# First-layer expert biases: from a matmul per tile to a row gathered per token

## The chip, the cores and the metric

One core of one Trainium2 chip runs the kernel. Its engines work side by side, each through its own queue of instructions in order, and wait for one another by semaphores: PE (matrix products), DVE (vector), ACT (scalar functions), POOL (GpSimd) and SP, which only issues transfers. The metric is the device time of one execution in microseconds (us). Before the change it is 154.29 us, the median of 3 runs (154.11 to 154.49).

## The reference

512 tokens of 128 features go through two graph layers and two expert layers:

```
x = x + gnn0(layernorm(x))            # 8-head masked attention
x = x + ffn0(layernorm(x))            # one expert of 8 per token (this change)
x = x + gnn1(layernorm(x))            # masked attention on cosines of keys and queries
x = x + ffn1(layernorm(x))            # two experts of 8 per token, all 8 computed
```

The layer of this change, for all tokens at once:

```
H = gelu(xn @ W1 + b1)                # 512 x 512
probs = softmax(H @ Wg + bg)          # 8 gates
e = argmax(probs)
ffn0 = probs[e] * (H @ Wd[e] + bd[e]) # bd is 8 x 128
```

## The kernel before, in words

The 512 tokens are four tiles of 128 (t = 0 to 3), two halves of two tiles each (hf = 0, 1). Every large matrix is split by rounding into a high and a low part, and a product is three matmuls: high by high, high by low, low by high. The splitting of weights is POOL's and ACT's work, that of activations ACT's and DVE's. The weights come in 24 chunks of 128x512: 0 to 7 are the experts of the first layer, 8 to 23 those of the second, two to an expert. `split(c)` (lines 455 to 465) makes POOL's part of a chunk. From chunk 13 on ACT copies the high part (`high_part`) and POOL makes the low one, in two subtractions of 128x256 that follow each other without a wait.

All eight experts of the first layer are computed for every token. A tile's products stand in two banks of four experts (half = 0, 1). PE starts each bank with the biases: `expert_bias` (line 1530) multiplies a 128x128 matrix `sel` (ones in rows 0 and 32) by `bd_st`, which holds the biases' high part in row 0 and the low part in row 32, 128x512 at a time, with the accumulation open. The products of H with the experts' weights are added on top (`experts_by_part` for tiles 0 and 2, `experts_tile` for 1 and 3, `last_experts` for the second half of tile 3 in two pieces of 128x256).

`bd_st` comes about so: SP loads the 8 x 128 biases into 64 partitions (line 405, tile `part`), ACT rounds them (line 703), POOL subtracts (line 524), DVE zeroes the rows below (line 900), and SP copies `sel` out of another constant (line 412).

DVE combines: `combine(t, half)` (line 1079) adds four products to the row of x, each times its gate, with one instruction per expert (line 1075; one operand in PSUM, one in SBUF) and a wait between them. The gate of an expert not chosen is zero. The gate is `oh` (one at the token's expert) times `prec`, the reciprocal of the softmax's sum, which is the chosen probability, since the largest logit is subtracted first. The expert's number is in `topi`, made by `top_numbers` (line 1022), which also raises the semaphore `tops_read`, once for each half of the tokens.

The order of the work is written out by hand on every engine. The part that matters:

- PE: `experts_by_part(0, 0)`, `experts_tile(1)` with `rows_back(1)` and `first_hidden(1)` woven in, `experts_by_part(2, 1)` with `features_back(0)`, `keys_queries(0)`, `logits(1)`, `features_back(1)` and `logits_back(1)`, `experts_tile(3)`, `last_experts` 0 and 1 with `features_back(2)`, then the second graph layer. `features_back(t)` (line 1604) waits until both halves of tile t are combined, and transposes its rows; what follows in the queue waits with it.
- DVE: `first_rows_low(1)`, `first_gates(0)`, `combine` of tile 0, the low parts of H for the second half (`hidden_low(1, c)`, line 977, for which tile 2's products wait), `rows_statistics(0)`, `combine` of tile 1, the second half's logits and gates, `combine` of tiles 2 and 3 with statistics and the keys' bounds (`bound`, line 1093) between.
- POOL: splits of chunks 8 to 20, then the powers of -0.5 that the normalisations need (`power`, `norms`) with the splits of chunks 21 to 23 between them, then the rows of the second graph layer (`centred_rows`, `x3_whole`), then the sums of the last layer (`add_part`).

In the second expert layer DVE makes low parts (lines 1210, 1212) and then the gates (`routing`). PE turns these (`weights_turned`, line 1802), ACT copies them, and SP spreads them over the partitions by transfers for which DVE's line 1248 waits.

Of the kernel before, what the change touches and what calls it, by code (L numbers as in the profile page):

```python
# [10 lines left out]
ALU = mybir.AluOpType  # L11
# [28 lines left out]
def _place(table, sizes):  # L40
    at = 0
    for name, size in sizes:
# [7 lines left out]
                         ("wv", 2 * P)])  # L50
N_LATE = _place(LATE, [("wo", D), ("w1", HID), ("wg0", KT * E), ("wkq", 2 * D), ("wg1", E), ("b2T", E), ("sum8", E), ("bg0", 1),
                       ("sel", P)])
ROWS = {}
# [39 lines left out]
LAST_BANK = 3  # L93
CENTRED = 3
KQ_BANK = [5, 4]
PV2_BANK = [0, 0, 1, 6]
# [6 lines left out]
def build(nc, x, adj, early, late, rows, ones, bd, chunks, out):  # L103
# [16 lines left out]
    with ExitStack() as ctx:  # L120
# [21 lines left out]
        rows_sb = sb("rows_sb", [P, N_ROWS])  # L142
        bd_st = sb("bd_st", [P, E * D], F32R)
        adj_at = place()
# [9 lines left out]
        identb = sb("identb", [P, P], BF16)  # L154
        sel = sb("sel", [P, P], F32R)
        msgT = sb("msgT", [P, N])
# [28 lines left out]
        part = sb("part", [P, 2, N])  # L185
        bd_sb = part[0:2 * BLOCK, :, :].rearrange("p a b -> p (a b)")
        idle = sb("idle", [P, P], BF16)
# [76 lines left out]
        def tok(t):  # L264
# [6 lines left out]
        names = """ld_x ld_base ld_all ld_keys ld_wv ld_late ld_rows ld_ones ones_made ones_first st_out mask_made msg_made identb_made  # L271
            sel_made ln1 ln2 ln4 fr pr_mm pr_hi pr_lo v_mm v_made v_biased xT1_tr xT1 mt_tr mt_made sa
            rowmax negm_made nm_tr nm_in sb_mm exp1 pv1 o_copied o_tr o_normed at_tr at_copied op_mm x1_made
# [4 lines left out]
            part_made acc_made fin_tr out_made power_in power_out split w1_made chain_v pool_chain  # L278
            zeroed zeroed_k zeroed_w wg_made wg1_made bd_hi bd_made ld_bd lg1_copied lg1_tr
            fs_made centred x3_ss x3_whole lg0_copied lg0_tr warmed w_hi_a xbo_made centre_made wkq_mm wkq_made  # L280
# [7 lines left out]
        spread_of = {e: (i, b - a) for i, (a, b) in enumerate(WB_LOADS) for e in range(a, b)}  # L288
        w_rows = nc.dram_tensor("w_rows", (E, N), F32, kind="Internal").ap()
        ld_chunks = [sem(f"ld_chunks{i}") for i in range(len(LOADS))]  # L290

# [73 lines left out]
        def _(sp):  # L365
# [37 lines left out]
            for c in range(4, 8):  # L403
                load_chunk(sp, c)
            sp.dma_start(bd_sb, bd.partition_broadcast(2 * BLOCK)).then_inc(S["ld_bd"], 16)
            for c in range(8, SLOTS):
# [3 lines left out]
            load_chunk(sp, SLOTS)  # L410
            sp.wait_ge(S["ld_late"], 16)
            sp.dma_start(sel[:, :].bitcast(F32), l_("sel")).then_inc(S["sel_made"], 16)

# [18 lines left out]
        def _(pool):  # L432
# [80 lines left out]
            for c in range(WD_CHUNKS):  # L513
# [6 lines left out]
                                    ALU.add).then_inc(S["xbo_made"], 1)  # L520
            low = slice(BLOCK, 2 * BLOCK)
            pool.wait_ge(S["bd_hi"], 1)
            pool.wait_ge(S["xbo_made"], 1)
            nc.gpsimd.tensor_tensor(bd_st[low, :], bd_sb[low, :], bd_st[low, :], ALU.subtract)\
                .then_inc(S["bd_made"], 1)
            pool.wait_ge(S["bd_made"], 1)
            wg = l_("wg0").rearrange("p (k e) -> p k e", k=KT)
# [11 lines left out]
            pool.wait_ge(S["ln2"], 4)  # L539
            for c in range(14, 21):  # L540
                split(c)
            power("f0")
            split(21)
            split(22)
            power("f1")
            norms(0)
            split(23)
            norms(1)

            def centred_rows(t):  # L550
# [8 lines left out]
            power("f3")  # L559
            norms(3)  # L560
            power("ln4a")
            power("ln4b")
            power("ln4c")
            pool.wait_ge(S["ln4"], CENTRED)
            for t in range(CENTRED):
                nc.gpsimd.tensor_scalar(x3[:, t, :], x3[:, t, :], mv[:, t, 0:1], None, ALU.add)\
                    .then_inc(S["x3_whole"], 1)
            for e in range(1, E - 2):
                add_part(e)

        @block.scalar
        def _(act):
# [114 lines left out]
            for k in range(2, STEPS):  # L687
                if k == 5:
                    outputs_copy(0, 1)
                if k == 6:  # L690
                    attended_copy(0)
                    act.wait_ge(S["wkq_mm"], 1)
                    nc.scalar.copy(l_("wkq"), ps[:, 7, 2 * P:4 * P]).then_inc(S["wkq_made"], 1)
                if k == 2:
                    mask_copy(1, slice(2, T))
                exponentials(2 * k)
                if k + 1 < STEPS:
                    max_into_queries(k + 1)
                if k == 3:
                    outputs_copy(0, 0)  # L700
                if k == 4:
                    act.wait_ge(S["ld_bd"], 16)
                    nc.scalar.copy(bd_st[0:2 * BLOCK, :], bd_sb).then_inc(S["bd_hi"], 1)
                exponentials(2 * k + 1)
# [3 lines left out]
            nc.scalar.activation(warm[:, :], warm[:, :], ACT.Gelu).then_inc(S["warmed"], 1)  # L708
            act.wait_ge(S["bd_made"], 1)
            hidden_first(0, 0)  # L710
# [150 lines left out]
        def _(dve):  # L861
# [37 lines left out]
            nc.vector.memset(idle[:, :], 0.0).then_inc(S["zeroed_w"], 1)  # L899
            nc.vector.memset(bd_st[2 * BLOCK:P, :].bitcast(F32), 0.0).then_inc(S["zeroed_w"], 1)  # L900
            def normalise_rows(src, dst, tiles, name, done):
# [168 lines left out]
            def add_expert(t, half, i):  # L1070

                bank, e = TILE_BANK[t] + half, half * EH + i
                if t == T - 1 and e >= E - 2:
# [225 lines left out]
        def _(pe):  # L1299
# [253 lines left out]

            def last_experts(i, after):
# [5 lines left out]
                cols = half_cols(i)  # L1560
                mm(ps[:, bank, front], sel[:, :], bd_st[:, EH * D + 2 * P * i:EH * D + 2 * P * (i + 1)], True, False)
                for k in range(KT):
                    c = 2 * k + 1
                    last = three_terms(ps[:, bank, front], h_hi[:, k, tok(t)], h_lo[:, k, tok(t)],
                                       w_hi[:, c, cols], w_lo[:, c, cols], False, k == KT - 1)
                    if k == KT - 1:
# [5 lines left out]
            def experts_by_part(t, hf, after):  # L1572

                bank = TILE_BANK[t]
                if hf == 0:
                    pe.wait_ge(S["split"], WD_CHUNKS)
                    pe.wait_ge(S["sel_made"], 16)
                    pe.wait_ge(S["bd_made"], 1)
# [3 lines left out]
                for half in range(2):  # L1582
                    expert_bias(t, half)

# [7 lines left out]
                for k in range(KT):  # L1592
                    pe.wait_ge(S["h0_hi"], KT * hf + k + 1)
                    for half in range(2):
                        for w in (w_hi, w_lo):
                            mm(ps[:, bank + half, :], h_hi[:, k, tok(t)], w[:, 2 * k + half, :], False, False)
                    if k:
# [239 lines left out]
def _layout(inputs):  # L1837
# [14 lines left out]
    for h in range(2):  # L1852
# [9 lines left out]
    bv[:, ONES_COL] = 1.0  # L1862
    sel = np.zeros((P, P), f)
    sel[0] = sel[BLOCK] = 1.0

    sum8 = np.zeros((P, E), f)
# [28 lines left out]
        "bg0": bg0,  # L1895
        "sel": sel,
    }
# [5 lines left out]
    for h in range(4, H):  # L1903
# [10 lines left out]
        "ones": ones.reshape(BLOCK, (H - 4) * N),  # L1914
        "bd": g["L0_ffn_bd"].reshape(-1),
        "chunks": np.concatenate([wd, w12], axis=0),
# [18 lines left out]
```

## Time and profile before

| | us |
|---|---|
| median of 3 runs | 154.29 |
| the profiled execution | 153.97 |
| its span, first to last instruction | 152.2 |

| engine | busy us | share of the span |
|---|---|---|
| PE matmul | 143.4 | 94% |
| DVE | 113.9 | 75% |
| ACT | 94.2 | 62% |
| POOL | 88.5 | 58% |

TensorE's granted clock was 0.995 of full speed over the span. The first table says that 1.77 us of the profiled execution lie outside the span. The second is an average over stages: which engine holds the others up has to be read stage by stage, from who waits for whom.

### The profile page before, as it was taken

How to read it: one execution, taken by the hardware profiler on the slowest of the kernel's cores; microseconds unless marked ns; L12 is line 12 of the kernel's file. 1: busy time of each engine (PE TensorE's matmuls, PEld its weight loads, DVE VectorE, ACT ScalarE, POOL GpSimd, SP SyncE). 2: the span in 40 equal slices, each digit the busy share in tenths (PEclk: the TensorE clock that was granted, in tenths of full speed). 3: DMA queues.
4: the chain of work that ended last, by engine and by line, in shares of the span. 5: the costliest groups of instructions: out<-in, count | busy, mean ns of one | idle time of the engine just before them, and what ended most of it. 6: DMA issues, size and time to landing. Idle time of an engine off the chain costs nothing.

```text
span 152.2 us, 2663 instructions
## 1 busy us (share of the span) xinstructions
PE 143.4 (94%) x846; PEld 107.8 (71%) x846; DVE 113.9 (75%) x327; ACT 94.2 (62%) x189; POOL 88.5 (58%) x124
## 2 busy tenths in 40 slices
PE   7698899999999999999899999989999999999991
PEld 2246576557786678887678987767878888888880
DVE  3779899768564269669978972625996999999973
ACT  3267769358689976179334367659895865775600
POOL 8779999999987999799477452350000033033030
PEclk9999999999999999999999999999999999999998
DMA  4997748992001776000000000000002690000002
GB/s 163 335 277 197 164 94 277 328 298 76 4 2 22 267 249 227 0 0 0 2 4 0 0 0 4 0 0 0 0 6 72 184 277 26 0 0 0 4 0 69
DMA packets 8093, 13.81 MB, mean 91 GB/s; under 512 B 1224, under 2 KB 2248, under 8 KB 8016
## 3 DMA queue, kind: packets, MB, share of 16 engines
q1 hardware_dynamic: 7392, 13.06, 28.1%
q0 software_dynamic: 288, 0.30, 0.9%
q10 hardware_dynamic: 400, 0.30, 0.7%
q8 instruction: 7, 0.11, 0.3%
q14 instruction: 6, 0.05, 0.1%
HBM read 11.86 MB, written 0.28 MB: 80 GB/s over the span
## 4 chain that ended last, share of the span: by engine, by line
PE 70%; DVE 15%; issue 5%; DMA 4%; ACT 2%; POOL 1%; POOLq 1%; DVEq 0%; SPq 0%
PE ps L1301 65%; DMA q_st<-h_lo 2%; DVE x L1075 2%; DMA x_sb<-in_x 2%; DVE w_hi L1212 1%; DVE ps L928 1%; PE ps L1367 1%; POOL root L452 1%; DVE part L1248 1%; ACT big L836 1%; POOLq L120 1%; DVE h_lo L977 1%; DVE x L1257 1%; DVE h_lo L1212 1%; DVE xn L896 1%
## 5 line engine op out<-in xcount | busy, mean ns | idle before, releaser
L486 POOL TENSOR_TENSOR o_sb<-o_sb,part 128x512 f32<-128x512 f32 x5 | 6.9, 1382 | 38.1 <-DVE part L1248 32.5
L928 DVE CUSTOM_DVE_ANT_0 ps<-ps,mask 128x512 f32<-128x512 f32 x32 | 22.1, 702 | 5.0 <-PE ps L1301 4.8
L836 ACT ACTIVATE big<-ps,early_sb 128x512 f32<-128x512 f32 x32 | 20.7, 682 | 8.1 <-PE ps L1301 8.1
L616 ACT ACTIVATE big<-ps 128x1024 f32<-128x1024 f32 x16 | 16.4, 1027 | 6.3 <-PE ps L1301 6.0
L1301 PE MATMUL ps<-q_st,k_st 128*128 128x256 f32 x64 | 18.3, 374 | 0.0
L1301 PE MATMUL ps<-k_st,q_st 96*128 96x512 f32 x32 | 14.2, 454 | 1.5 <-DVE mx L928 1.1
L1301 PE MATMUL ps<-maskT,identb 128*128 128x512 bf16 (+3 forms) x42 | 15.0, 357 | 0.0
L1301 PE MATMUL ps<-w_hi,h_hi 128*128 128x512 f32 (+1 forms) x36 | 14.1, 392 | 0.0
L1301 PE MATMUL ps<-w_lo,h_hi 128*128 128x512 f32 (+1 forms) x36 | 13.2, 368 | 0.0
L1212 DVE TENSOR_TENSOR h_lo<-big,h_hi 128x512 fp32r<-128x512 f32 x16 | 12.5, 811 | 0.9 <-ACT h_hi L844 0.6
L1301 PEld LDWEIGHTS ps<-q_st,k_st 128*128 128x128 f32 x64 | 12.5, 195 | 0.9
L1212 DVE TENSOR_TENSOR w_hi<-big,w_hi 128x512 fp32r<-128x512 f32 x16 | 12.4, 810 | 0.5 <-ACT w_hi L844 0.2
L1301 PE MATMUL ps<-w_hi,h_lo 128*128 128x512 f32 (+1 forms) x36 | 12.0, 374 | 0.5 <-DVE h_lo L977 0.5
L1075 DVE SCALAR_TENSOR_TENSOR x<-ps,gate,x 128x128 f32<-128x128 f32 x32 | 11.2, 350 | 1.0
L452 POOL TENSOR_TENSOR root<-base,minus_half 128x1 f32<-128x1 f32 (+2 forms) x10 | 6.4, 650 | 9.2 <-DVE base L1180 5.3
L463 POOL TENSOR_TENSOR w_lo<-w_raw,w_hi 128x256 fp32r<-128x256 f32 x12 | 8.9, 742 | 1.0
L464 POOL TENSOR_TENSOR w_lo<-w_raw,w_hi 128x256 fp32r<-128x256 f32 x12 | 9.0, 750 | 0.0
L1301 PEld LDWEIGHTS ps<-k_st,q_st 96*128 96x128 f32 x32 | 5.9, 188 | 4.3 <-issue 2.0
L1301 PEld LDWEIGHTS ps<-w_hi,h_lo 128*128 128x128 f32 x36 | 6.6, 188 | 2.0 <-DVE h_lo L977 0.9
L1301 PE MATMUL ps<-big,v_sb 128*32 128x256 f32 x128 | 7.9, 383 | 0.0
L495 POOL TENSOR_SCALAR mask<-adj_sb 128x512 bf16<-128x512 int32 x4 | 7.7, 1929 | 0.3
L460 POOL TENSOR_SCALAR w_hi<-w_raw 128x512 fp32r<-128x512 f32 x12 | 7.9, 655 | 0.0
(261 smaller groups left out, 392.1 us busy)
## 6 DMA issues: line engine op xcount, KB each, us to landing
w_raw<-in_chunks SPq DMA_DIRECT2D x12, 256.0 KB, 6.4
w_raw<-w_rows SPq DMA_DIRECT2D x8, 256.0 KB, 4.5
adj_sb<-in_adj SPq DMA_DIRECT2D x4, 256.0 KB, 5.0
k_raw<-in_chunks SPq DMA_DIRECT2D x4, 256.0 KB, 3.4
big<-in_chunks SPq DMA_DIRECT2D x4, 256.0 KB, 3.6
late_sb<-in_late SPq DMA_DIRECT2D x1, 540.5 KB, 5.7
q_raw<-in_chunks SPq DMA_DIRECT2D x2, 256.0 KB, 5.4
early_sb<-in_early SPq DMA_DIRECT2D x1, 387.0 KB, 3.9
```

Source lines behind the costliest of these rows:

```text
L452: nc.gpsimd.tensor_tensor(root[:, a:b], base[:, a:b], minus_half[:, 0:b - a], ALU.pow)\
L460: then(nc.gpsimd.tensor_scalar(hi, raw, 1.0, 0.0, ALU.mult, ALU.add))
L463: nc.gpsimd.tensor_tensor(lo[:, half_cols(0)], raw[:, half_cols(0)], hi[:, half_cols(0)], ALU.subtract)
L464: nc.gpsimd.tensor_tensor(lo[:, half_cols(1)], raw[:, half_cols(1)], hi[:, half_cols(1)], ALU.subtract)\
L486: nc.gpsimd.tensor_tensor(acc[:, :], acc[:, :], part[:, e % 2, :], ALU.add).then_inc(S["acc_made"], 1)
L495: nc.gpsimd.tensor_scalar(mask[:, t, :], adj_sb[:, t, :], 0.0, MASKED, ALU.is_equal, ALU.mult)\
L616: nc.scalar.activation(big[:, 2 * h:2 * h + 2, :], ps[:, b:b + 2, :], ACT.Exp, scale=DH ** -0.5)\
L836: nc.scalar.activation(whole[:, c, :], ps[:, (c + 1) % 4, :], ACT.Gelu, bias=e_("fb1", i, E * KT)).then_inc(S["h_act"], 1)
L928: nc.vector.tensor_tensor_reduce(out=ps[:, n % 2, :], in0=ps[:, n % 2, :], in1=mask[:, t, :], scale=1.0, scalar=-3e38, op0=ALU.add, op1=AL ...
L1075: return nc.vector.scalar_tensor_tensor(out=x2[:, t, :], in0=ps[:, bank, i * D:(i + 1) * D], scalar=gate[:, t, e:e + 1], in1=(x1 if e == 0 ...
L1212: nc.vector.tensor_tensor(low[:, c, :], whole[:, c, :], high[:, c, :], ALU.subtract)\
L1301: return nc.tensor.matmul(out_, lhsT, rhs, start=start, stop=stop, skip_group_check=True)
```

## The change

The bias matmuls go, with all that prepared them. In their place each token fetches the bias row of its own expert from HBM: one indirect DMA per tile, issued by POOL, with the expert's number as the index. DVE then adds the row, times `prec`, as the last step of the tile's second half. `hidden_low(1, 0)` moves in front of `combine(0, 1)`. On POOL the splits of chunks 19 to 23 move behind the norms and powers of the second graph layer: no splits are queued among the fetches of tiles 0 and 1, nor among those of tiles 2 and 3 and the norms around them.

```diff
@@ SP
-            sp.dma_start(bd_sb, bd.partition_broadcast(2 * BLOCK)).then_inc(S["ld_bd"], 16)
...
-            sp.wait_ge(S["ld_late"], 16)
-            sp.dma_start(sel[:, :].bitcast(F32), l_("sel")).then_inc(S["sel_made"], 16)
@@ POOL
-            nc.gpsimd.tensor_tensor(bd_st[low, :], bd_sb[low, :], bd_st[low, :], ALU.subtract)\
-                .then_inc(S["bd_made"], 1)
...
             pool.wait_ge(S["ln2"], 4)
-            for c in range(14, 21):
+            split(14)
+            def bias_row(t):
+                pool.wait_ge(S["tops_read"], t // 2 + 1)
+                nc.gpsimd.indirect_dma_start(
+                    out=bd_row[:, t, :], out_offset=None, in_=bd,
+                    in_offset=bass.IndirectOffsetOnAxis(ap=topi[:, t, 0:1], axis=0)).then_inc(bias_there[t], 16)
+            bias_row(0)
+            bias_row(1)
+            for c in range(15, 19):
                 split(c)
             power("f0")
-            split(21)
-            split(22)
             power("f1")
             norms(0)
-            split(23)
+            bias_row(2)
             norms(1)
+            bias_row(3)
...
             norms(3)
+            split(19)
+            split(20)
...
                     .then_inc(S["x3_whole"], 1)
+            for c in range(21, 24):
+                split(c)
@@ ACT
-                if k == 4:
-                    act.wait_ge(S["ld_bd"], 16)
-                    nc.scalar.copy(bd_st[0:2 * BLOCK, :], bd_sb).then_inc(S["bd_hi"], 1)
...
-            act.wait_ge(S["bd_made"], 1)
             hidden_first(0, 0)
@@ DVE
-            nc.vector.memset(bd_st[2 * BLOCK:P, :].bitcast(F32), 0.0).then_inc(S["zeroed_w"], 1)
...
+            def add_bias(t):
+                dve.wait_ge(bias_there[t], 16)
+                return nc.vector.scalar_tensor_tensor(out=x2[:, t, :], in0=bd_row[:, t, :], scalar=prec[:, t:t + 1],
+                                                      in1=x2[:, t, :], op0=ALU.mult, op1=ALU.add)
...
+                if (t, half) in BIASED:      # (0, 1), (1, 1), (2, 1), (3, 1)
+                    then(ins)
+                    ins = add_bias(t)
                 ins.then_inc(S["combined"], 1)
...
             combine(0, 0)
+            hidden_low(1, 0)
             combine(0, 1)
-            for c in range(KT):
+            for c in range(1, KT):
                 hidden_low(1, c)
@@ PE
-            def expert_bias(t, half):
-                mm(ps[:, TILE_BANK[t] + half, :], sel[:, :], bd_st[:, half * EH * D:(half + 1) * EH * D], True, False)
...
-                    expert_bias(t, half)
...
-                                           w_hi[:, c, :], w_lo[:, c, :], False, k == KT - 1)
+                                           w_hi[:, c, :], w_lo[:, c, :], k == 0, k == KT - 1)
```

## Rows read from the trace of the kernel before

**Rows 1.** Busy us by stretch: PE, PEld (weight loads), DVE, ACT, POOL; clock, DMA.

```profile
65.00:74.00 9.00, 8.52 (x44) 6.68 (x42) 7.54 (x19) 7.70 (x16) 8.16 (x12) 1.00 0.00 1
74.00:90.00 16.00, 16.00 (x98) 13.59 (x97) 13.57 (x56) 6.41 (x28) 9.71 (x16) 1.00 0.00 1
```

**Rows 2.** The chain of waits: start us, us on the chain, what.

```profile
78.70 0.11 PE ps L1610
...
85.07 0.11 PE ps L1610
...
88.84 0.11 PE ps L1610
```

**Rows 3.** Instructions on tile bd_st: ns min/median/max, first and last start us.

```profile
L1301 PE MATMUL ps<-bd_st,sel x9: 277/390/504, 53.9 to 85.4; 128*128 128x512 f32 x7, 128*128 128x256 f32 x2
```

**Rows 4.** Timeline of PE: start us, us, instruction; full and half-width bias.

```profile
62.80 0.39 PE L1301 MATMUL ps<-bd_st,sel 128*128 128x512 f32 x1
63.03 0.39 PE L1301 MATMUL ps<-w_hi,h_hi 128*128 128x512 f32 x1
...
83.62 0.28 PE L1301 MATMUL ps<-bd_st,sel 128*128 128x256 f32 x1
83.74 0.27 PE L1301 MATMUL ps<-w_hi,h_hi 128*128 128x256 f32 x1
```

**Rows 5.** Timeline of DVE, 66 to 90 us: gates, low parts, adds, kept rows.

```profile
66.31 0.61 DVE L1058 TENSOR_SCALAR logit<-prob 128x16 f32<-128x16 f32 x1
...
68.42 0.59 DVE L1065 TENSOR_TENSOR gate<-oh,prec 128x16 f32<-128x16 f32 x1
...
72.14 2.31 DVE L977 TENSOR_TENSOR h_lo<-part,h_hi 128x256 fp32r<-128x256 f32 x4
...
74.98 3.04 DVE L1075 SCALAR_TENSOR_TENSOR x<-ps,gate,x 128x128 f32<-128x128 f32 x8
...
80.95 0.17 DVE L1065 TENSOR_TENSOR gate<-oh,prec 128x16 f32<-128x16 f32 x1
...
82.78 1.50 DVE L1075 SCALAR_TENSOR_TENSOR x<-ps,gate,x 128x128 f32<-128x128 f32 x4
...
88.54 0.16 DVE L1098 SCALAR_TENSOR_TENSOR rs<-base,ss 128x2 f32<-128x2 f32 x1
...
89.25 0.29 DVE L1120 SCALAR_TENSOR_TENSOR xf<-f_sb,x 128x128 f32<-128x128 f32 x1
```

**Rows 6.** Line 977 (low parts of H), durations as in rows 3.

```profile
L977 DVE TENSOR_TENSOR h_lo<-part,h_hi x8: 408/425/1308, 52.1 to 74.0; 128x256 fp32r<-128x256 f32 x8
```

**Rows 7.** Timeline of POOL: splits, a norm, the rows x3.

```profile
63.35 0.73 POOL L463 TENSOR_TENSOR k_st<-k_raw,k_st 128x256 fp32r<-128x256 f32 x1 [0.72 <-DVE xn L896]
...
68.24 0.74 POOL L464 TENSOR_TENSOR q_st<-q_raw,q_st 128x256 fp32r<-128x256 f32 x1
...
80.62 0.70 POOL L471 TENSOR_TENSOR rs<-rs,minus_half 128x2 f32<-128x2 f32 x1 [1.24 <-DVE rs L1098]
...
99.36 1.81 POOL L566 TENSOR_SCALAR x<-x,mv 128x128 f32<-128x128 f32 x3
```

**Rows 8.** Line 332, transfers that POOL and others issue: ns of issue; us to landing.

```profile
L332 POOL DMA_DIRECT2D k_st<-h_hi x6: 484/486/764, 11.3 to 14.0; - x6
...
DMA to landing us min/median/max: 1.9/2.4/3.1
```

**Rows 9.** Timeline of ACT: the last gelu of the second half.

```profile
69.90 0.47 ACT L637 ACTIVATE part<-ps,early_sb 128x256 f32<-128x256 f32 x1
```

**Rows 10.** Timeline of all engines, 103 to 119 us: second expert layer.

```profile
103.81 0.43 DVE L1210 CAST h_hi<-big 128x512 fp32r<-128x512 f32 x1 [1.67 <-ACT big L836]
...
110.72 0.19 DVE L1236 TENSOR_TENSOR gate<-prob,oh 128x32 f32<-128x32 f32 x1
...
111.82 0.60 PE L1802 MATMUL ps<-early_sb,gate 128*8 128x128 f32 x4
...
118.18 0.75 DVE L1248 SCALAR_TENSOR_TENSOR o_sb<-ps,late_sb,w_raw 128x512 f32<-128x512 f32 x1 [1.62 <-DMA w_raw<-w_rows]
```

More of the change, by code:

```diff
@@ L50 @@
                          ("wv", 2 * P)])
-N_LATE = _place(LATE, [("wo", D), ("w1", HID), ("wg0", KT * E), ("wkq", 2 * D), ("wg1", E), ("b2T", E), ("sum8", E), ("bg0", 1),
-                       ("sel", P)])
+N_LATE = _place(LATE, [("wo", D), ("w1", HID), ("wg0", KT * E), ("wkq", 2 * D), ("wg1", E), ("b2T", E), ("sum8", E), ("bg0", 1)])
 ROWS = {}
@@ L94 @@
 CENTRED = 3
+BIASED = [(0, 1), (1, 1), (2, 1), (3, 1)]
 KQ_BANK = [5, 4]
@@ L142, in build @@
         rows_sb = sb("rows_sb", [P, N_ROWS])
-        bd_st = sb("bd_st", [P, E * D], F32R)
+        bd_row = sb("bd_row", [P, T, D])
         adj_at = place()
@@ L154, in build @@
         identb = sb("identb", [P, P], BF16)
-        sel = sb("sel", [P, P], F32R)
         msgT = sb("msgT", [P, N])
@@ L185, in build @@
         part = sb("part", [P, 2, N])
-        bd_sb = part[0:2 * BLOCK, :, :].rearrange("p a b -> p (a b)")
         idle = sb("idle", [P, P], BF16)
@@ L271, in build @@
         names = """ld_x ld_base ld_all ld_keys ld_wv ld_late ld_rows ld_ones ones_made ones_first st_out mask_made msg_made identb_made
-            sel_made ln1 ln2 ln4 fr pr_mm pr_hi pr_lo v_mm v_made v_biased xT1_tr xT1 mt_tr mt_made sa
+            ln1 ln2 ln4 fr pr_mm pr_hi pr_lo v_mm v_made v_biased xT1_tr xT1 mt_tr mt_made sa
             rowmax negm_made nm_tr nm_in sb_mm exp1 pv1 o_copied o_tr o_normed at_tr at_copied op_mm x1_made
@@ L278, in build @@
             part_made acc_made fin_tr out_made power_in power_out split w1_made chain_v pool_chain
-            zeroed zeroed_k zeroed_w wg_made wg1_made bd_hi bd_made ld_bd lg1_copied lg1_tr
+            zeroed zeroed_k zeroed_w wg_made wg1_made lg1_copied lg1_tr
             fs_made centred x3_ss x3_whole lg0_copied lg0_tr warmed w_hi_a xbo_made centre_made wkq_mm wkq_made
@@ L289, in build @@
         w_rows = nc.dram_tensor("w_rows", (E, N), F32, kind="Internal").ap()
+        bias_there = [sem(f"bias_there{t}") for t in range(T)]
         ld_chunks = [sem(f"ld_chunks{i}") for i in range(len(LOADS))]
@@ L520, in _ @@
                                     ALU.add).then_inc(S["xbo_made"], 1)
-            low = slice(BLOCK, 2 * BLOCK)
-            pool.wait_ge(S["bd_hi"], 1)
-            pool.wait_ge(S["xbo_made"], 1)
-            nc.gpsimd.tensor_tensor(bd_st[low, :], bd_sb[low, :], bd_st[low, :], ALU.subtract)\
-                .then_inc(S["bd_made"], 1)
-            pool.wait_ge(S["bd_made"], 1)
             wg = l_("wg0").rearrange("p (k e) -> p k e", k=KT)
@@ L1560, in last_experts @@
                 cols = half_cols(i)
-                mm(ps[:, bank, front], sel[:, :], bd_st[:, EH * D + 2 * P * i:EH * D + 2 * P * (i + 1)], True, False)
                 for k in range(KT):
@@ L1564, in last_experts @@
                     last = three_terms(ps[:, bank, front], h_hi[:, k, tok(t)], h_lo[:, k, tok(t)],
-                                       w_hi[:, c, cols], w_lo[:, c, cols], False, k == KT - 1)
+                                       w_hi[:, c, cols], w_lo[:, c, cols], k == 0, k == KT - 1)
                     if k == KT - 1:
@@ L1576, in experts_by_part @@
                     pe.wait_ge(S["split"], WD_CHUNKS)
-                    pe.wait_ge(S["sel_made"], 16)
-                    pe.wait_ge(S["bd_made"], 1)
                     pe.wait_ge(S["exp1"], 2 * STEPS)
@@ L1581, in experts_by_part @@
                     pe.wait_ge(S["h0_act"], 2 * KT)
-                for half in range(2):
-                    expert_bias(t, half)
                 def low(k):
@@ L1594, in experts_by_part @@
                     for half in range(2):
-                        for w in (w_hi, w_lo):
-                            mm(ps[:, bank + half, :], h_hi[:, k, tok(t)], w[:, 2 * k + half, :], False, False)
+                        mm(ps[:, bank + half, :], h_hi[:, k, tok(t)], w_hi[:, 2 * k + half, :], k == 0, False)
+                        mm(ps[:, bank + half, :], h_hi[:, k, tok(t)], w_lo[:, 2 * k + half, :], False, False)
                     if k:
@@ L1862, in _layout @@
     bv[:, ONES_COL] = 1.0
-    sel = np.zeros((P, P), f)
-    sel[0] = sel[BLOCK] = 1.0
     sum8 = np.zeros((P, E), f)
@@ L1895, in _layout @@
         "bg0": bg0,
-        "sel": sel,
     }
@@ L1914, in _layout @@
         "ones": ones.reshape(BLOCK, (H - 4) * N),
-        "bd": g["L0_ffn_bd"].reshape(-1),
+        "bd": g["L0_ffn_bd"],
         "chunks": np.concatenate([wd, w12], axis=0),
```

## The prediction

> **What bounds the kernel now.** I read the chain of waits first, then busy time by stretch, then the timelines of PE, DVE, POOL and ACT where the chain changes engine. The chain is PE's nearly throughout. It leaves PE once in the stage of this change: DVE's first low part of H for tile 2 (72.14 us, and the longest of its line, 1.31) [rows 5, 6] holds it until 73.45, and PE idles 9.00 - 8.52 = 0.48 us [rows 1]. From 74 to 90 us PE has no idle time, but DVE is 85% busy there (13.57 of 16) [rows 1], and three times PE's next step, features_back (78.70, 85.07, 88.84 us) [rows 2], is one that waits for DVE's adds. So PE bounds this stage with DVE close behind: work moved from PE to DVE gains only as far as DVE has room.
>
> **What goes from PE.** Nine bias matmuls, seven of 512 columns and two of 256 [rows 3]. Their durations overlap the next matmul; what they take of the queue is the distance to the next start, 63.03 - 62.80 = 0.23 us and 83.74 - 83.62 = 0.12 us [rows 4]. Sum: 7 x 0.23 + 2 x 0.12 = 1.85 us. By place: tile 0 0.46, tile 1 0.46, tile 2 0.46, tile 3 0.47.
>
> **What goes elsewhere.** POOL's subtraction, ACT's rounding, DVE's memset and two transfers go, all long before PE's first use of the biases at 53.9 us [rows 3]. I give these nothing: they lie beside PE's work on the first attention, and gone they cover nothing either.
>
> **What DVE gets.** Four adds of 128x128. No row has this operation; the nearest is line 1120, the same instruction with both operands in SBUF: 0.29 us [rows 5]. With the gap to the next, as the four adds of 1.50 us show (0.375 each) [rows 5], I take 0.34 us; bounds 0.29 and, if POOL holds it up as below, 0.34 + 0.74.
>
> **POOL holding DVE up.** The gate product of line 1065 took 0.59 us at 68.42 and 0.17 us at 80.95, same shape; the first ended (69.01) as POOL's split of 68.24 to 68.98 did [rows 5, 7]. The low part at 72.14 took 1.31 us where 0.42 is usual [rows 5, 6]. So DVE instructions that have both operands in SBUF (or one plain one, line 1058: 0.61 us [rows 5]) wait for the end of a running split, up to 0.74 us and at times for the next one too.
>
> The Trainium skill ("SBUF — State Buffer", section on who interferes with whom) says that a DVE operation with two SBUF inputs contends with GpSimd's reads, and that the second to issue blocks fully. The trace agrees, with the 0.59 against 0.17 us above. The rule speaks against this change: the adds that DVE does already have one operand in PSUM and by it never block, while the new ones can. By it the bias of tile 0 costs up to 0.74 us more than the 0.34; that those of tiles 1 to 3 meet no split leaves them alone.
>
> **Tile 0 and 1, step by step (times of the profile before).** PE reaches rows_back(1) behind three bias matmuls, 0.69 us sooner, and ACT and DVE were idle waiting for it, so the gates begin at 66.31 - 0.69 = 65.62 and took 2.70 us (to 69.01) [rows 5]. POOL now does split 14 (63.35, two halves of 0.73: to 64.8 [rows 7]), then two gathers. POOL's hold for a gather is shown by no row. Lower bound 0.48 us, a plain transfer it issued [rows 8]; upper bound 3.1 us, the longest from issue to landing [rows 8]. I take 1.0, nearer to the issue, for it is an issue, with 128 rows. So the splits start again at 66.8, and most of the gates run unblocked: seven instructions of some 0.2 us and their waits, 1.6 us, plus 0.2 for one blocked, ending at 67.4 instead of 69.01. Then combine(0, 0) 1.55 to 69.0, hidden_low 0.42 with an average block of 0.3 to 69.7, combine(0, 1) to 71.25, the bias 0.34 with a block of 0.3 to 71.9. Three low parts are 0.42 and twice 0.33 (the distance of the unblocked ones: 2.31 - 1.31 over three [rows 5, 6]), 0.3 more for a block: 73.3. Before, this point was at 72.14 + 2.31 = 74.45. It is 1.1 earlier. The bias row of tile 0 is needed at 71.25 and lands by 64.8 + 3.0 = 67.8. Statistics and combine(1) are as before and the bias adds 0.34: tile 1 is combined at 74.98 + 3.04 - 1.1 + 0.34 = 77.3.
>
> PE alone could reach features_back(1) at 78.70 - 1.38 (six bias matmuls) - 0.48 = 76.85. Its start on tile 2 also waits for ACT's last gelu, 69.90 + 0.47 = 70.37 [rows 9], which is 0.7 earlier with its inputs; so rather 77.0. Low part 0 is there by 69.7, so the old stall is gone. But DVE is a little later than PE: the stall moves to features_back(1), which goes at 77.35, a gain of 1.35 us at that point. From here on I count in times relative to this shift.
>
> **Tile 2.** PE comes to features_back(2) 0.35 sooner (0.23 and 0.12): 84.72. DVE ends combine(2, 1) at 82.78 + 1.50 = 84.28, and now + 0.34 = 84.62 [rows 5]. No stall, if the row is there. POOL's norm ends at 80.62 + 0.70 = 81.32 [rows 7], the gather starts then, and the row is needed at 84.28: 2.96 us. I take landing at 3.0 us from issue: the plain median 2.4 [rows 8] plus half a microsecond for the longer hold. So it just does. POOL is free again at 82.3, before DVE has the input of norms(1), which it makes just ahead of the adds of 82.78 [rows 5].
>
> The Trainium skill ("DMA: Bandwidth & Descriptors", anatomy of one DMA) gives about 2.0 us fixed and bytes over 436 GB/s for a GpSimd transfer: an estimate of 2.15 us for 64 KB by that page, against this trace's 2.4 median for less data. By it the row would be early by 0.8 us; the sum would be the same.
>
> **Tile 3.** By now DVE carries two more adds. PE would be at features_back(3) 0.47 sooner; DVE ended the tile just ahead of 88.54 [rows 5] and now ends it at 89.2. PE goes at 89.25 instead of 88.84: 0.4 given back. The bound behind it (88.54) is 0.68 later, through POOL's power and ACT's scaling to keys_back: 0.5 given back in all.
>
> **Tail.** Splits 21 to 23 now start behind x3, at 99.36 + 1.81 = 101.2, and six halves of 0.73 run to 105.6 [rows 7]. DVE's low parts start at 103.81 [rows 10], so it is held up, 0.3 to 1.0 us. The gates of the last layer, 110.91 [rows 10], are turned by PE at 111.82 [rows 10], a slack of at most 0.9, less what PE needs to start. I charge 0.1. Behind it DVE's first weighing at 118.18 already waits 1.62 us for the spread gates [rows 10]. Splits 19 and 20 run where nothing of the chain is DVE's or POOL's, and cost nothing.
>
> **Sum.** -1.35 + 0.5 + 0.1 = -0.75 us. The profiled execution took 153.97 (span 152.2, 1.77 around it), 0.32 under the median; so 153.2 for it and 154.29 - 0.75 = 153.5 for the median.
>
> **Rivals.**
> 1. All of DVE's extra work hides, and PE keeps its whole 1.85 us and the 0.48 of stall: 154.29 - 2.3 = 152.0. For it: the chain is PE's. Against it: DVE's 85%, and that features_back follows DVE's adds by half a microsecond.
> 2. The blocks eat the gain. Splits 15 to 18 run to 66.8 + 8 x 0.73 = 72.6. I charged 0.9 us of block for low part 0, the bias of tile 0 and the next low part. If each meets a split in full, 0.74, that is 2.2, and tile 1 is combined 1.3 later, past PE's arrival: -0.75 + 1.3 = +0.55, 154.8; at three quarters of it 154.3. I put this case at 154.4. For it: 1.31 us at 72.14, where one low part waited for two halves of a split. Against it: between splits at 68 us DVE's small instructions got in after each half.
> 3. The gather is slow, the other side. If POOL holds it 2 us and it lands 4.5 from issue, the row of tile 2 is 1.5 late at DVE, and features_back(2) with it; splits 15 to 18 run to 74.6 and block two more low parts (0.3): -0.75 + 1.8 = +1.05, 155.3. Each microsecond of landing beyond 3.0 costs one, so it makes the kernel slower from 3.0 + 0.75 + 0.46 = 4.2 us on. For it: an indexed fetch of 128 rows is more than any transfer that POOL issues here. Against it: the longest landing of line 332 is 3.1 [rows 8].
>
> That the change does not do what it says can show in one way: a fetch still in flight when split 15 starts. That falls under rival 2.
>
> **How the numbers follow.** A difference of 0.3%, 0.46 us, is about what measurement can tell from none. The forecast 0.50, with a range of its own of 152.7 to 154.0 (no blocks, or half as much again); rival 1 0.11; rival 2 0.24, of it 0.18 within 0.3% and 0.06 slower; rival 3 0.15. Of the forecast 0.06 lies within 0.3%. Faster 0.44 + 0.11 = 0.55, same 0.06 + 0.18 = 0.24, slower 0.06 + 0.15 = 0.21. The range reaches most of the way to rival 1 and to rival 3, which leaves out some 0.2: 152.4 to 155.1.
>
> **What would show it.** Right: no matmul on bd_st and PE's features_back(1) waiting for line 1075 or the new add; first gates ending 1.5 us sooner; POOL's gather about 1.0 us; each new add near 0.3 us with no wait for a transfer; features_back(3) waiting near 0.9 us for DVE. Wrong: DVE waiting for bd_row (rival 3), new adds and low parts of over 0.7 us (rival 2), or a PE row without waits for DVE (rival 1); and PE waiting at weights_turned, which I gave 0.1.

## The result and the profile after

The changed kernel takes 155.06 us (median of 20 runs, 154.35 to 157.8) where the kernel before, in runs beside it, takes 154.24 us (20 runs, 153.5 to 157.88). The ratio is 1.0056, with a 95% interval of 1.0041 to 1.0071: slower by 0.56%, beyond the 0.3% that can be told from no change, and on the other side of the forecast (153.5). The ratio leaves out runs in the chip's slower state, such as that of 157.8 us at a granted clock of 0.989. The profiled execution took 155.46 us (span 153.6, clock 0.997); that of before 153.97 (152.2, 0.995). In two decimals the spans are 153.64 and 152.15: 1.49 us lie between them.

Not all of it belongs to the change. I laid both traces side by side at fixed points of PE's program (the end is that of the span, in two decimals). The first is rows_back(0), where PE turns the first rows after attention; it lies ahead of the biases' first use. Columns 2 on are counted from it, in us:

| kernel | rows_back(0) at | rows_back(1) | features_back(0) | (1) | (2) | (3) | weights_turned | end |
|---|---|---|---|---|---|---|---|---|
| before | 48.04 | 17.03 | 26.03 | 30.51 | 36.87 | 40.63 | 63.78 | 104.11 |
| after | 49.11 | 16.33 | 24.50 | 30.00 | 36.32 | 40.92 | 64.14 | 104.53 |
| difference | +1.07 | -0.70 | -1.53 | -0.51 | -0.55 | +0.29 | +0.36 | +0.42 |

1.07 us came before the change's stage, and 0.42 us from there on. Below, a time of after "less 1.07" is one that can be compared with a time of before.

The four fetches, the four new adds and the landing, from the view of the tile bd_row of after (ns minimum/median/maximum, first and last start in us):

```profile
L535 POOL DMA_INDIRECT bd_row<-in_bd,topi x4: 972/1021/1125, 65.8 to 84.5; - x4
L1080 DVE SCALAR_TENSOR_TENSOR x<-bd_row,prec,x x4: 353/391/690, 72.9 to 89.6; 128x128 f32<-128x128 f32 x4
...
DMA to landing us min/median/max: 2.6/2.8/2.8
```

A fetch holds POOL for 1.0 us and lands in 2.6 to 2.8, about as forecast, and no DVE instruction waits for bd_row; tile 2's comes just in time (issued at 82.12, there 2.6 us later, needed at 84.91). An add takes 0.35 us when nothing holds it, 0.43 for tile 2 and 0.69 for tile 0.

PE's waits in after, 50 to 115 us (in total, times, longest), and the two rows where the chain now changes engine:

```profile
PE ps L1609 <- DVE x L1080: 1.9, 3, 0.8
```

```profile
79.11 0.33 PE L1609 MATMUL ps<-early_sb,x 128*128 128x128 f32 x1 [0.81 <-DVE x L1080]
...
90.03 0.33 PE L1609 MATMUL ps<-early_sb,x 128*128 128x128 f32 x1 [0.74 <-DVE x L1080]
```

PE had no idle time from 74 to 90 us before [rows 1]. After, the same view shows (PE, PEld, DVE, ACT, POOL, clock, DMA):

```profile
65.00:74.00 9.00, 8.61 (x44) 6.71 (x43) 7.15 (x19) 7.62 (x17) 8.50 (x11) 1.00 0.07 15
74.00:90.00 16.00, 14.49 (x84) 11.65 (x82) 14.42 (x55) 5.45 (x25) 6.52 (x10) 1.00 0.04 10
```

PE is idle for 1.51 us of the second stretch, and DVE is busy for 90% of it (85% before). The step features_back (line 1609, 1610 before) waits three times for the new add, 1.9 us in all (0.39 us of it at tile 0, in the first stretch). That is about the 1.85 us of matmuls that left PE.

Why DVE is late stands in its timeline in after (start us, us, instruction):

```profile
66.67 0.25 DVE L1057 TENSOR_SCALAR logit<-prob 128x16 f32<-128x16 f32 x1
...
67.70 0.69 DVE L1033 TENSOR_TENSOR oh<-rows_sb,topf 128x16 f32<-128x16 f32 x1
...
68.49 0.58 DVE L1064 TENSOR_TENSOR gate<-oh,prec 128x16 f32<-128x16 f32 x1
...
70.65 0.76 DVE L976 TENSOR_TENSOR h_lo<-part,h_hi 128x256 fp32r<-128x256 f32 x1
...
72.87 0.69 DVE L1080 SCALAR_TENSOR_TENSOR x<-bd_row,prec,x 128x128 f32<-128x128 f32 x1
73.59 0.83 DVE L976 TENSOR_TENSOR h_lo<-part,h_hi 128x256 fp32r<-128x256 f32 x1
...
78.70 0.35 DVE L1080 SCALAR_TENSOR_TENSOR x<-bd_row,prec,x 128x128 f32<-128x128 f32 x1
...
84.95 0.43 DVE L1080 SCALAR_TENSOR_TENSOR x<-bd_row,prec,x 128x128 f32<-128x128 f32 x1
```

and in POOL's beside it:

```profile
65.82 1.12 POOL L535 DMA_INDIRECT bd_row<-in_bd,topi  x1 [0.17 <-issue]
67.25 0.97 POOL L535 DMA_INDIRECT bd_row<-in_bd,topi  x1 [0.30 <-issue]
68.25 0.76 POOL L459 TENSOR_TENSOR k_st<-k_raw,k_st 128x256 fp32r<-128x256 f32 x1
68.95 0.74 POOL L460 TENSOR_TENSOR k_st<-k_raw,k_st 128x256 fp32r<-128x256 f32 x1
```

Every DVE instruction here with both big operands in SBUF is long: oh 0.69 us, the gate 0.58 (0.17 when free [rows 5]), the low part 0.76 and the first of the next three 0.83 (0.42 when free [rows 6]), the add 0.69 (0.35 when free). The fetches pushed the splits to 68.25, and DVE's work of this kind, moved forward behind the earlier matmuls, lies under them nearly without a gap.

### The profile page after: what moved, and what is told of

It reads as the page before. It is cut to its first block, busy times and chain, and to the rows that moved or that the text cites. A ratio compares the mean times of both kernels' runs of the same rounds, so it can differ in the third digit from the quotient of the medians.

```text
span 153.6 us, 2650 instructions
## 1 busy us (share of the span) xinstructions
PE 143.4 (93%) x837; PEld 106.6 (69%) x837; DVE 115.6 (75%) x330; ACT 93.1 (61%) x188; POOL 91.4 (59%) x127
## 4 chain that ended last, share of the span: by engine, by line
PE 62%; DVE 23%; DMA 4%; issue 4%; ACT 3%; POOL 1%; POOLq 1%; DVEq 0%; ACTq 0%
PE ps L1309 57%; DVE x L1074 7%; DMA q_st<-h_lo 2%; DVE ps L927 2%; DMA x_sb<-in_x 2%; DVE h_lo L976 1%; DVE x L1080 1%; POOL root L448 1%; PE ps L1375 1%; DVE stats L877 1%; ACT big L836 1%; POOLq L120 1%; DVE x L1265 1%; ACT xn L802 1%; DVE xn L896 1%
## 5 line engine op out<-in xcount | busy, mean ns | idle before, releaser
L1220 DVE TENSOR_TENSOR h_lo<-big,h_hi 128x512 fp32r<-128x512 f32 x16 | 13.1, 855 | 0.4 <-ACT h_hi L844 0.2
L1309 PEld LDWEIGHTS ps<-w_hi,h_hi 128*128 128x128 f32 x36 | 6.9, 193 | 1.7 <-issue 0.4
```

Of the source, the lines that this page charges most:

```text
L1220: nc.vector.tensor_tensor(low[:, c, :], whole[:, c, :], high[:, c, :], ALU.subtract)\
L1309: return nc.tensor.matmul(out_, lhsT, rhs, start=start, stop=stop, skip_group_check=True)
```

## The experiments

The theory: the change is slower because POOL's splits, now later and denser against DVE's new order, hold up DVE; and PE, freed of 1.85 us, waits for DVE instead. Rivals: the new placement in SBUF; the adds themselves; the reordering of low parts and splits that came with the change; the fetches. Each kernel is given with its ratio to the kernel before in runs beside it, and with points of its trace counted from rows_back(0) as above.

**Once more, and with the old placement.** r2 is the changed kernel itself; the other is the changed kernel with unused tensors of the old sizes, so that every other tensor lies in SBUF where it lay before.

> The changed kernel once more, for its early stage: is PE at rows_back(0) at 49.11 us again, as in its first profiled execution, or near 48.2 as in the four other profiles? Theory A (from rows_back(0) on, the change costs 0.33 us by the profiles; the rest of the 0.8 us is scatter before 48 us): near 48.2, and 1.002 to 1.006 of the kernel before. Theory B (what precedes is itself slower in the changed kernel): 48.7 or later again, DMA q_st<-h_lo again over 3.3 us to landing, 1.005 or more.

154.84 us against 154.31, ratio 1.002 (0.9998 to 1.0042). rows_back(0) at 48.61, features_back(1) at 29.98, the end at 104.52. So rows_back(0) lies between what the two theories had.

```diff
         late_sb = sb("late_sb", [P, N_LATE])
+        pad_late = sb("pad_late", [P, P])
...
         bd_row = sb("bd_row", [P, T, D])
+        pad_bd = sb("pad_bd", [P, E * D - T * D])
...
+        pad_sel = sb("pad_sel", [P, P])
```

> The changed kernel with unused tensors of the old sizes, so that every other tensor lies where it lay before in SBUF. Theory A (the loss is DVE's new adds and POOL's blocks, between 66 and 90 us; that the profiled execution of the changed kernel was already 1.06 us late at 48 us is scatter of transfers): no difference, about 1.005 of the kernel before, and at 48 us the late 1 us comes or goes by chance. Theory B (a part of the loss is made before 48 us, by where things lie): 0.5 us or more comes back, at most 1.001, and PE's rows_back(0) is near 48.1 us.

154.57 us against 153.73, ratio 1.0044 (1.001 to 1.0077); rows_back(0) at 48.21, features_back(1) at 29.97, the end at 104.50. The placement is not the cause. And in three profiles (after, r2, this one) the part behind rows_back(0) is 104.50 to 104.53 us, 0.4 more than before, while rows_back(0) itself wanders from 48.21 to 49.11.

**The matmuls alone.** The kernel before, in which the first expert layer's biases are left out (no matmul on bd_st; the first product of each bank starts the sum).

```diff
-                mm(ps[:, TILE_BANK[t] + half, :], sel[:, :], bd_st[:, half * EH * D:(half + 1) * EH * D], True, False)
...
-                                           w_hi[:, c, :], w_lo[:, c, :], False, k == KT - 1)
+                                           w_hi[:, c, :], w_lo[:, c, :], k == 0, k == KT - 1)
```

> The kernel before without its nine bias matmuls (the biases are left out of the result); their preparation stays. This is PE's saving alone. Theory A: of 1.85 us DVE lets through what it had in hand, 0.69 at the gates and 0.3 to 0.8 behind PE: about 1.0 us less, 0.993 to 0.994. If PE's whole saving counts (my rival 1), 2.0 to 2.3 less, 0.986. If it counts for nothing, 1.000.

153.3 us, ratio 0.9966 (0.994 to 0.9992). rows_back(1) at 16.35, features_back(1) at 29.40, the end at 103.05: 1.06 us less than before. PE waits there for DVE, though DVE has no add to do:

```profile
77.57 0.33 PE L1610 MATMUL ps<-early_sb,x 128*128 128x128 f32 x1 [0.47 <-DVE x L1075]
```

So even free of charge, the nine matmuls are worth 1.1 us by the trace, and not the 1.85 that they take of PE. The times give less, 0.5 us (0.1 to 0.9), which is under the 1.0 that I expected.

**The orders alone.** The kernel before with two things that came with the change: hidden_low(1, 0) ahead of combine(0, 1), and splits 19 to 23 later. No fetch, no add.

```diff
-            for c in range(14, 21):
+            for c in range(14, 19):
...
+            for c in range(21, 24):
+                split(c)
...
+            hidden_low(1, 0)
...
-            for c in range(KT):
+            for c in range(1, KT):
```

> The kernel before, biases by matmul, with only the new orders: hidden_low(1, 0) ahead of combine(0, 1) on DVE, splits 19 to 23 late on POOL. Theory A: PE's stall of 0.48 us goes, the late splits give 0.1 back: 0.3 less, 0.997 to 0.999. Rival: the late splits block DVE's low parts of the second expert layer and cost 0.3 or more, 1.000 to 1.003; then PE waits at weights_turned or DVE's line 1248 comes later.

153.62 us, ratio 0.9976 (0.995 to 1.0002). features_back(1) at 29.74, the end at 103.48. By the trace the orders gain 0.63 us: the stall at the low part [rows 5] goes with them alone. By the times it is 0.4 us, and the interval just reaches none. So the move of the biases, taken by itself, costs 104.53 - 103.48 = 1.05 us by the traces.

**Without DVE's adds.** The changed kernel, the fetches and DVE's waits for them kept, the four adds left out (the biases are not added). A kernel without those waits too was planned and gave no time.

```diff
-                    then(ins)
-                    ins = add_bias(t)
+                    dve.wait_ge(bias_there[t], 16)
```

> The changed kernel without the four adds of the biases (the biases are left out of the result); DVE still waits for each fetch. Theory A, counted from rows_back(0): the adds (0.69 + 0.35 + 0.43 + 0.35, and gaps) leave DVE; PE goes at features_back(1) near 29.3 us behind rows_back(0) instead of 30.0, at features_back(3) near 39.5 instead of 40.9, and the kernel is 1.2 to 1.5 us faster than the changed one, 0.996 to 0.998 of the kernel before. Rival (fetches and blocks cost the time, not the adds): features_back(3) stays over 40.4, at most 0.5 us faster.

154.2 us, ratio 1.0013 (0.9981 to 1.0045), less of a gain than I expected. features_back(1) at 29.44, still behind a wait of 0.80 us for DVE's line 1074; features_back(3) at 39.57, 1.35 sooner than in after. The adds cost 0.56 us at features_back(1), and DVE is late there without them all the same; at features_back(3) they are most of it. But the end is at 104.15 and gives only 0.38 of that 1.35. The rest went behind weights_turned (62.85): the trace shows DVE's first weighing of the second layer and PE behind it,

```profile
118.43 0.75 DVE L1255 SCALAR_TENSOR_TENSOR o_sb<-ps,late_sb,w_raw 128x512 f32<-128x512 f32 x1 [2.55 <-DMA w_raw<-w_rows]
```

```profile
119.28 0.47 PE L1308 MATMUL ps<-h_hi,k_st 128*128 128x512 f32 x1 [0.73 <-issue]
```

where before that wait was 1.62 us [rows 10]. SP sent w_rows at 112.5 in this kernel and in the quiet one below; w_raw, which needs it stored, was sent at 115.1 here and at 114.3 there. So this one transfer took 2.6 us in place of 1.8, and PE, which comes to its next product as the weighing ends, has no room for it: 0.73 us. It also happened in the kernel with POOL's add below (2.3 us, PE waited 0.58). What makes the transfer long now and then, I don't know.

**POOL quiet.** The changed kernel, where POOL's second fetch waits for the first gates and splits 15 to 18 wait for all low parts of H.

```diff
             bias_row(0)
+            pool.wait_ge(S["gate0"], 1)
             bias_row(1)
+            pool.wait_ge(S["h0_lo"], 2 * KT)
             for c in range(15, 19):
```

> The changed kernel with POOL quiet while DVE makes gates and low parts: the fetch of tile 1 waits for the gates, and splits 15 to 18 wait until DVE's last low part. Theory A (POOL's fetch and splits held DVE's instructions with two SBUF inputs): the first gates take 1.8 us instead of 2.4, low part and bias add of tile 0 lose 0.35 each, the three low parts 0.4; DVE is 1.6 sooner at tile 1, of which PE uses 1.0, and with no more given back than before the kernel is 1.0 us faster than the changed one, 0.998 to 1.000 of the kernel before. Rival (the durations are DVE's own): gates stay at 2.4 us and no difference from the changed kernel, 1.005.

153.3 us against 154.31, ratio 0.993 (0.9906 to 0.9955). features_back(1) at 28.47 with no wait, 1.53 sooner than in after; the end at 103.13. That is the theory: the same instructions on all engines, and with POOL's moved in time the loss becomes a gain, by the times a larger one than the 0.998 to 1.000 that I expected. (Tile 1's add now meets a split and takes 0.84 us; PE has no wait from it.) DVE's timeline in this kernel:

```profile
66.88 0.17 DVE L1035 TENSOR_TENSOR oh<-rows_sb,topf 128x16 f32<-128x16 f32 x1
...
67.17 0.17 DVE L1066 TENSOR_TENSOR gate<-oh,prec 128x16 f32<-128x16 f32 x1
...
70.81 0.35 DVE L1082 SCALAR_TENSOR_TENSOR x<-bd_row,prec,x 128x128 f32<-128x128 f32 x1
71.19 1.09 DVE L978 TENSOR_TENSOR h_lo<-part,h_hi 128x256 fp32r<-128x256 f32 x3
...
75.90 0.84 DVE L1082 SCALAR_TENSOR_TENSOR x<-bd_row,prec,x 128x128 f32<-128x128 f32 x1
```

**Which of the two waits.** First only the fetch's.

```diff
             bias_row(0)
+            pool.wait_ge(S["gate0"], 1)
             bias_row(1)
```

> The changed kernel, where only POOL's second fetch (tile 1) waits until DVE has made the first gates; splits 15 to 18 follow it at once. Theory (POOL's fetches and splits each hold up DVE instructions that have two operands in SBUF): the gates run free, 1.4 us instead of 2.4, but the splits then start about 0.6 us later and still meet the low part of tile 1, the bias of tile 0 and the three lows, and the bias of tile 1 too. Tile 1 is combined 0.3 to 0.6 us sooner than in the changed kernel: features_back(1) at 29.4 to 29.7 us after rows_back(0) (changed 30.00, both waits 28.47), ratio to the kernel before 0.997 to 1.000. Rival (only the fetch matters, the splits don't): as with both waits, 28.5, ratio 0.993.

155.52 us against 153.76, ratio 1.0133 (1.0105 to 1.0161). Four of its six runs had a granted clock of 0.989; the two at 1.0 took 154.91 and 154.95, 0.75% over the kernel before. The trace (clock 1.0) has features_back(1) at 30.12 and the end at 104.73, 0.20 later than after: I had expected 29.4 to 29.7, and the rival 28.5. DVE and PE in its timeline:

```profile
67.14 0.17 DVE L1065 TENSOR_TENSOR gate<-oh,prec 128x16 f32<-128x16 f32 x1
...
71.85 2.59 DVE L977 TENSOR_TENSOR h_lo<-part,h_hi 128x256 fp32r<-128x256 f32 x3
```

```profile
78.45 0.33 PE L1610 MATMUL ps<-early_sb,x 128*128 128x128 f32 x1 [1.41 <-DVE x L1081]
```

The gates are free as expected, and the three low parts behind them take 2.59 us, 0.86 each. The splits had only moved on. Then only the splits' wait.

```diff
             bias_row(1)
+            pool.wait_ge(S["h0_lo"], 2 * KT)
             for c in range(15, 19):
```

> The changed kernel, where only splits 15 to 18 wait until DVE has made all low parts of H; the two fetches run one behind the other as in the changed kernel. Theory: the second fetch still holds up one instruction of the gates by 0.5 us (1.9 us in all), nothing behind it is held up but the bias of tile 1; DVE is then 1.0 us or more sooner than in the changed kernel and PE becomes the bound: features_back(1) at 28.5 to 28.9 us after rows_back(0), ratio 0.993 to 0.996. Rival (only the fetch matters): features_back(1) near 30.0, ratio 1.002 to 1.005 as the changed kernel.

153.53 us, ratio 0.9976 (0.9955 to 0.9997); features_back(1) at 28.46, the end at 103.21, 1.32 sooner than in after. PE's row (rows_back(0) is at 48.57) has no wait:

```profile
77.03 0.33 PE L1610 MATMUL ps<-early_sb,x 128*128 128x128 f32 x1
```

By the trace all of the quiet kernel's gain at features_back(1) comes from this one wait. The ratio is less good than the 0.993 to 0.996 expected and the quiet kernel's 0.993, which was timed in another set of runs; their traces differ by 0.08 us behind rows_back(0), so I don't read that as an effect of the fetch.

Here part of my theory fell. I had it that a fetch, too, holds DVE, from the 0.69 us of oh at 67.70 in after, 0.45 us into the second fetch. In this kernel the same fetch stands at the same place:

```profile
66.69 0.97 POOL L535 DMA_INDIRECT bd_row<-in_bd,topi  x1 [0.30 <-issue]
72.62 0.74 POOL L459 TENSOR_TENSOR k_st<-k_raw,k_st 128x256 fp32r<-128x256 f32 x1 [4.96 <-DVE h_lo L977]
```

```profile
67.14 0.18 DVE L1034 TENSOR_TENSOR oh<-rows_sb,topf 128x16 f32<-128x16 f32 x1
...
67.42 0.18 DVE L1065 TENSOR_TENSOR gate<-oh,prec 128x16 f32<-128x16 f32 x1
...
71.44 1.09 DVE L977 TENSOR_TENSOR h_lo<-part,h_hi 128x256 fp32r<-128x256 f32 x3
```

oh starts 0.45 us into the fetch again, and takes 0.18. The one difference is that no split stands behind the fetch. So it is the split that holds oh in after. Unheld, oh would have ended at 67.88, and the split's row starts at 68.25: the hold begins at least 0.37 us ahead of the row. The Trainium skill ("Perfetto Trace Analysis", section on the DMA instruction that GpSimd issues) says that the recorded end of such an instruction is when the last of GpSimd's processors has written its descriptors; by that the others could begin the split behind it sooner, which would fit, but no run here shows them. The Trainium skill ("SBUF — State Buffer", section on who interferes with whom) says that a DVE operation with two SBUF inputs contends only with a GpSimd instruction that reads SBUF. With the fetch and the split apart, as here, the traces agree as far as they go: 0.18 us beside a fetch, 0.58 to 0.69 with a split beside or right behind it. They do not show when the fetch reads its indices, which lie in SBUF.

**Quiet alone.** The kernel of the orders, biases by matmul, with the splits' wait.

```diff
+            split(14)
+            pool.wait_ge(S["h0_lo"], 2 * KT)
-            for c in range(14, 19):
+            for c in range(15, 19):
```

> The kernel before (biases by matmul) with the DVE order and late splits 19 to 23 of the changed one, and splits 15 to 18 waiting for all low parts of H. Theory: with the biases on PE, PE is the bound of this stage (features_back(1) at 29.74 us with the order alone), so a DVE that nothing holds up gives nothing more: 29.6 to 29.8, ratio 0.997 to 0.998. Rival (the whole gain of the two waits is that POOL is quiet, the removed matmuls give nothing): features_back(1) near 28.5, ratio 0.993.

153.76 us against 153.76, ratio 0.9999 (0.998 to 1.0017). features_back(1) at 29.71 (orders alone 29.74), the end at 103.51 (103.48). In the kernel of the orders the splits hold only the gates, which take 2.69 us there and 1.36 here; its low parts come behind the last of them. While PE carries the biases, those blocks cost nothing. The time is 0.2% above the 0.997 to 0.998 that I had expected, and the profile does not show where.

**POOL adds one of them.** The kernel of the orders, splits waiting as above; tile 1's bias is fetched and added to x1 by POOL, the others by matmul.

```diff
+            def bias_added(t):
...
+                pool.wait_ge(bias_there[t], 16)
+                then(nc.gpsimd.tensor_scalar(bd_row[:, t, :], bd_row[:, t, :], prec[:, t:t + 1], None, ALU.mult))
+                nc.gpsimd.tensor_tensor(x1[:, t, :], x1[:, t, :], bd_row[:, t, :], ALU.add).then_inc(x1_biased, 1)
...
+            bias_row(1)
+            bias_added(1)
```

> A version that may beat both: biases by matmul for tiles 0, 2 and 3, tile 1's fetched and added to its input rows by POOL (0.6 + 0.4 us) while DVE combines tile 0; new orders, POOL quiet as in the run before. PE loses 0.46 us of matmuls, DVE gets nothing. Theory A: against the new orders alone, 0.23 us at the gates and 0.46 at features_back(1), so 0.3 to 0.5 better than their 0.9976: 0.994 to 0.997. If POOL's additions come late for combine(1, 0) or block DVE's gates, 0.997 to 1.000.

153.96 us against 154.31, ratio 0.9975 (0.9944 to 1.0006). features_back(1) at 29.34, 0.40 before the orders alone, and weights_turned 0.37 before; the end at 103.79, after the long transfer told of above. POOL's two instructions take 0.62 and 0.46 us, and nothing waits for them.

**The last tile back on PE.** The quiet kernel, with tile 3's bias by matmul as before, and with what prepares it: PE's 0.47 us of matmuls fill the 0.74 us in which it waits there.

```diff
-BIASED = [(0, 1), (1, 1), (2, 1), (3, 1)]
+BIASED = [0, 1, 2]
...
+                    if t not in BIASED:
+                        expert_bias(t, half)
```

> The changed kernel with both waits, and tile 3's bias by matmul as before: where PE waited 0.74 us for DVE's last add. DVE then ends tile 3 0.4 us sooner and PE's 0.47 us of matmuls fill a wait. Theory: features_back(3) at 39.1 to 39.2 us after rows_back(0) (39.46 with all four adds on DVE), ratio 0.990 to 0.993. Rival (what comes behind tile 3 is bound elsewhere): same time as with both waits, 0.993.

152.89 us against 153.76, ratio 0.9946 (0.9933 to 0.9959), the lowest median of all kernels here. But the ratio is above the 0.990 to 0.993 that I expected and above the quiet kernel's 0.993, timed in another set; that it beats the quiet kernel is shown by the traces alone. features_back(3) at 39.03, with a wait left of 0.22 us; the end at 102.86.

```profile
87.89 0.33 PE L1633 MATMUL ps<-early_sb,x 128*128 128x128 f32 x1 [0.22 <-DVE x L1093]
```

The steps by the trace, as the end counted from rows_back(0): before 104.11; the orders 103.48; POOL quiet as well 103.51; biases moved to DVE under a quiet POOL 103.21; the second fetch behind the gates 103.13; tile 3's bias back on PE 102.86. And the biases moved without a quiet POOL, the change as it is: 104.53. Each is one profile; the three profiles that share the changed kernel's instructions lie within 0.03 us of one another here.

## Why the prediction was wrong

**PE's lead.** Right: rows_back(1) 0.70 us sooner (forecast 0.69), and the gates began at 66.67 - 1.07 = 65.60 (65.62).

**The fetch.** Right: 0.97 to 1.13 us of POOL, landing in 2.6 to 2.8 (forecast 1.0 and 3.0). The third rival had no part.

**The first gates: the step that failed.** I let them take 1.8 us and end at 67.4, since POOL was to fetch while they ran, with 0.2 for one block. They took 2.4 and ended at 69.07 - 1.07 = 68.00. I had counted only the instructions that would lie beside a split's own row; two were held, by 0.5 and 0.4 us, the first of them ahead of the split's row. With the splits elsewhere the gates take 1.4 to 1.5.

**The blocks behind them.** Right in size, wrong in what they were worth. I charged 0.3 us each to the low part, the bias of tile 0 and the next lows; measured against the kernel whose splits wait, 0.76 - 0.43 = 0.33, 0.69 - 0.35 = 0.34 and 1.50 - 1.09 = 0.41. With the 0.9 of the gates the blocks sum to 2.0 us, close to the 2.2 of the second rival, which had put them in other places. That rival named the mechanism; I gave it 0.24.

**Tile 1.** DVE ended it at 77.98 (79.05 - 1.07), 0.68 later than the 77.3 forecast, and 0.6 of that is from the gates. features_back(1) gained 0.51 us, not 1.35. The other 0.15 of the miss is a misreading: I took its start of before from the chain's piece at 78.70 [rows 2], while the matmul starts at 78.55, as its row in the timeline of before shows:

```profile
78.55 0.27 PE L1610 MATMUL ps<-early_sb,x 128*128 128x128 f32 x1
```

**Tile 2.** Right that the row is there in time, and that the view marks no idle time of PE at features_back(2). But the 0.35 us that PE was to save was 0.04 (6.32 us from features_back(1) to (2), 6.36 before). PE goes at 85.43, just behind the end of the new add (84.95 + 0.43 = 85.38), and 0.27 us behind its last matmul instead of 0.12: a short wait for DVE, which it did not have before. The same misreading hid it: features_back(2) started at 84.91 and not at 85.07 [rows 2], so PE was to come at 84.56, ahead of the add's end at 84.62. The first row is of after, the second of before:

```profile
85.43 0.33 PE L1609 MATMUL ps<-early_sb,x 128*128 128x128 f32 x1
```

```profile
84.91 0.27 PE L1610 MATMUL ps<-early_sb,x 128*128 128x128 f32 x1
```

**Tile 3: the second step that failed.** I gave back 0.5 us. It was 0.80 by features_back(3) (10.92 us from features_back(1), 10.12 before). Two adds are 0.43 and 0.35 us; as PE already waited for DVE at features_back(1), they were paid in full (in the kernel without the adds the same stretch takes 10.13), and what PE saved in these tiles went into its waits.

**The tail.** I charged 0.1 us; from features_back(3) to the end it is 63.61 against 63.48, 0.13 more. That is not shown to be the late splits: the kernel before without its bias matmuls, which does not have them, takes 63.60 too, as do the orders alone.

Put together: -0.51 + 0.80 + 0.13 = +0.42 us behind rows_back(0), against -1.35 + 0.5 + 0.1 = -0.75. The times say +0.86 (0.0056 x 154.3, 0.63 to 1.10). The rest lies ahead of the stage of the change or in how its executions scatter. In after's trace the loss ahead of it is the landing of early transfers, 3.78 us for one whose counterpart took 2.92; in the other two profiles it is 0.17 and 0.57. Over all thirteen profiles rows_back(0) goes with one early transfer, ACT's k_st<-h_hi: where it took 3.6 to 4.2 us to land (after, r2, the kernel where only the splits wait, and the last one) rows_back(0) is at 48.57 to 49.11, and where it took 2.0 to 2.9 us, at 47.78 to 48.35. All four of the late ones have fetches and adds on DVE, and four others with fetches for all tiles are not late; so whether the change makes these transfers land later, and why, stays open, and with it about half of the measured loss.

## What to carry to other kernels

Work that leaves the bounding engine is worth what the next engine has room for: at 85% busy, DVE had none left once its blocks were counted, and PE, which saved 1.85 us, then waited 1.9 us for DVE. Before work with two SBUF operands goes to DVE, look at what POOL runs at that time, and give POOL's work that is needed late a wait that keeps it off; here that one wait moved the trace by 1.32 us. And an edit that comes along with a change can carry its gain: test it alone, as with the orders here (0.63 us by the trace).

## What the runs showed of the hardware

- A POOL tensor_tensor of 128x256 from SBUF holds a DVE instruction with two SBUF operands even when that starts ahead of its row, if the split stands right behind an indirect fetch: 0.68 or 0.69 us for oh in four profiles in place of 0.18. The fetch alone does not hold it (0.18 us beside one).
- An indirect fetch of 128 rows of 512 bytes takes POOL 0.97 to 1.13 us with 0.17 to 0.30 us ahead of each, and lands in 2.6 to 2.8 us.
- With splits running without a gap, three low parts of 128x256 on DVE take 2.59 us in place of 1.09, 0.86 apiece: about the distance of the splits (0.70 to 0.95 us there).
- The store of w_rows, from its issue to that of w_raw behind it, took 1.8 to 2.1 us in most profiles and 2.3 and 2.6 in two, and PE had no slack for these.
